# A whole transformer block as one schedule: dense units between attention steps, weights streamed tile by tile

**Trace summary.** The page is one execution under the profiler, slowest core; times in us unless marked ns, Lnnn a source line. Parts: engine busy times, 40 slices in busy tenths (PEclk is TensorE's granted clock), DMA queues, the critical chain, the costliest instruction groups (busy, mean ns, idle before and its releaser), DMA issues. The chain is left out here.

```text
span 1691.1 us, 24341 instructions
## 1 busy us (share of the span) xinstructions
PE 1487.7 (88%) x9384; PEld 1039.8 (61%) x9384; DVE 712.2 (42%) x1251; ACT 557.5 (33%) x818; POOL 218.0 (13%) x212
## 2 busy tenths in 40 slices
PE   2499999999969993799999999999366999999998
PEld 2378878788758882344444444444154888887886
DVE  6511112121244444678787787876044111111111
ACT  3621121212133331056566665666411111112120
POOL 5521120202000001000000000000121211102020
PEclk8589999999979996589999999999688999999999
DMA  5140102020146564816364453550373311010201
GB/s 168 60 159 26 50 6 68 0 74 0 50 143 175 152 179 111 93 29 95 59 99 75 76 102 59 97 78 31 102 221 135 143 34 42 13 62 6 68 0 62
DMA packets 108714, 135.20 MB, mean 80 GB/s; under 512 B 30288, under 2 KB 66848, under 8 KB 108000
## 3 DMA queue, kind: packets, MB, share of 16 engines
q1 hardware_dynamic: 99520, 101.65, 25.8%
q0 software_dynamic: 4704, 24.13, 5.1%
q10 hardware_dynamic: 4416, 8.39, 1.6%
HBM read 85.51 MB, written 48.10 MB: 79 GB/s over the span
## 5 line engine op out<-in xcount | busy, mean ns | idle before, releaser
L1076 ACT ACTIVATE a_probs<-a_pst 128x1024 f32<-128x1024 f32 (+3 forms) x384 | 296.3, 814 | 234.3 <-PE a_pst L1101 188.8
L1029 DVE TENSOR_REDUCE a_max_half<-a_psc 128x1 f32<-128x512 f32 (+2 forms) x448 | 266.3, 646 | 63.2 <-PE a_psc L1130 32.8
L1130 PE MATMUL a_psc<-a_ks,a_qs 48*128 48x512 f32 (+3 forms) x768 | 213.2, 418 | 58.4 <-DMA a_qs<-ql_scratch 38.0
L442 DVE TENSOR_TENSOR f_g<-f_sa,f_pb 128x512 f32<-128x512 f32 (+1 forms) x88 | 60.5, 687 | 430.1 <-ACT f_sa L483 430.1
L505 POOL TENSOR_TENSOR f_gl<-f_g,f_gh 128x512 fp32r<-128x512 f32 (+1 forms) x88 | 113.4, 1289 | 573.6 <-ACT f_gh L485 573.6
L483 ACT ACTIVATE f_sa<-f_pa 128x512 f32<-128x512 f32 (+1 forms) x88 | 52.6, 598 | 378.3 <-PE f_pb L526 378.3
L1152 PE MATMUL a_pst<-a_qs,a_ks 50*128 50x512 f32 (+3 forms) x768 | 163.1, 422 | 7.7 <-ACT a_probs L1076 6.7
L1130 PEld LDWEIGHTS a_psc<-a_ks,a_qs 48*128 48x128 f32 x768 | 100.8, 196 | 109.8 <-DVE a_max_half L1029 50.0
L1180 PE MATMUL a_po<-a_probs,a_vq 128*17 128x512 f32 (+3 forms) x1536 | 163.0, 496 | 0.0
L1152 PEld LDWEIGHTS a_pst<-a_qs,a_ks 50*128 50x128 f32 x768 | 73.2, 187 | 139.9 <-ACT a_probs L1076 110.9
L526 PE MATMUL f_pa<-f_xnh,w1h 128*128 128x512 f32 (+1 forms) x352 | 140.2, 398 | 2.8 <-DVE f_xnl L426 2.8
(11 more groups left out here) (158 smaller groups left out, 2275.1 us busy)
## 6 DMA issues: line engine op xcount, KB each, us to landing
a_ks<-kh_scratch SPq DMA_DIRECT2D x64, 128.0 KB, 6.9
a_qs<-qh_scratch SPq DMA_DIRECT2D x128, 64.0 KB, 6.0
o_scratch<-a_osb POOLq DMA_DIRECT2D x32, 256.0 KB, 4.7
f_res<-in_x SPq DMA_DIRECT2D x20, 256.0 KB, 2.7
f_res<-x_scratch SPq DMA_DIRECT2D x20, 256.0 KB, 2.6
f_xr<-in_x SPq DMA_DIRECT2D x18, 256.0 KB, 2.8
qxr<-x_scratch SPq DMA_DIRECT2D x18, 256.0 KB, 4.6
f_xr<-x_scratch SPq DMA_DIRECT2D x18, 256.0 KB, 2.7
```

Of the source, the lines that this page charges most:

```text
L442: nc.vector.tensor_tensor(g32[ht % 2][0:n, :], sa[ht % 2][0:n, :], pb[ht % 2][0:n, :], ALU.mult).then_inc(g_ok, 1)
L1029: nc.vector.tensor_reduce(to, scores, AX.X, ALU.max).then_inc(mx_ok, 1)
L1076: nc.scalar.activation(pr[g % 2][:, 2 * pair:2 * pair + 2, 0:width], pst[pair][:, :, 0:width], ACT.Exp, scale=SCALE).then_inc(ex_ok, 1)
L1130: last[x] = nc.tensor.matmul(outs[x][:, n, :], qs[q % RINGQ][at, i // HQ, p, i % HQ * P:(i % HQ + 1) * P], ks[q % RINGQ][at, p, half * HAL ...
```

**Starting point.**

| | before |
|---|---|
| time, median of 3 runs | 1687.44 us (1684.52 to 1729.62) |
| the profiled execution | 1692.79 us, span 1691.1 us |
| TensorE matmul (PE) busy | 1487.7 us, 88% |
| TensorE weight load (PEld) busy | 1039.8 us, 61% |
| VectorE (DVE) busy | 712.2 us, 42% |
| ScalarE (ACT) busy | 557.5 us, 33% |
| GpSimd (POOL) busy | 218.0 us, 13% |
| DMA | 135.20 MB, mean 80 GB/s |

**Reference program.**

```python
# x: (2, 1024, 512) f32; 32 heads of 16; hidden 1376; w1, w2, w3 are int4 pairs with a scale per group of 64
def ffn(x, w1, s1, w2, s2, w3, s3):
    W1, W3, W2 = dequant_q40(w1, s1), dequant_q40(w3, s3), dequant_q40(w2, s2)
    return (silu(x @ W1.T) * (x @ W3.T)) @ W2.T
def attn(x, wq, wk, wv, wo):
    q, k, v = rope(x @ wq.T), rope(x @ wk.T), x @ wv.T
    probs = softmax(causal(q @ k.T * 16 ** -0.5))      # per head
    return (probs @ v) @ wo.T
x = x + 0.5 * ffn(layernorm(x), ...)
x = x + attn(layernorm(x), ...)
x = x + 0.5 * ffn(layernorm(x), ...)                    # the same weights again
```

**Change tried.** The blocks become one static list of work items in the order of the program, in units of one PSUM bank (at most three held at once): `a`, `b`, `y` for the feed-forward products, `qk`, `v`, `o` for the projections, `turn` and `prep` for transposes. `schedule()` puts items one by one before the first quad, then some of them after each of the 192 attention steps, then the rest one by one; every engine walks the same list. First-batch attention runs beside the second half of the first feed-forward layer and its projections, second-batch attention beside the output projection and the second feed-forward layer of the first batch.

Weights are no longer kept on chip: each is prepared just ahead of its first use in one of `R = 4` slots of 1 MB, written to device memory, and streamed back for each later use. One queue (SyncE) issues the transfers in the order of the list. The transposed scores have one pair of banks instead of two, the maxima two banks instead of three, quads' keys and queries two buffers instead of three. Queries and keys are computed transposed, the rotation is done on 512 tokens at a time, and silu is formed from tanh.

```diff
+R = 4
+BANKS = 3
+GR = 5
+LEAD = 21
+LEFT = 10
+PASSES = [("f1", 0), ("f1", 1), ("q", 0), ("q", 1), ("f1", 2), ("f1", 3), ("q", 2), ("q", 3),
+          ("o", 0), ("o", 1), ("f2", 0), ("f2", 1), ("o", 2), ("o", 3), ("f2", 2), ("f2", 3)]
+GROUPS = [range(0, 4), range(4, 8), range(8, HT)]
...
+def events_of_step(g):
+    q, parts = g // NS, [[], []]
+    if g % NS == 0:
+        parts[1].append(EVENT[q * EVENTS + EVENTS - 1])
+    for part in range(2):
+        n = 2 * (g % NS) + part - 3
+        if n >= 0 and q + 1 < QUADS:
+            parts[part].append(EVENT[(q + 1) * EVENTS + n])
+    return parts
...
+def schedule():
+    weight = lambda i: {"turn": 0.2, "prep": 0.2, "prepq": 0.2}.get(ITEMS[i][0], float(ITEMS[i][0] in PE_KINDS))
...
+    spans = [(0, 80, at, early), (80, NS * BQ, early, project), (NS * BQ, NS * BQ + 7, project, project),
+             (NS * BQ + 7, STEPS, project, left)]
+    for lo, hi, a, b in spans:
+        total = sum(map(weight, range(a, b)))
+        done, i = 0.0, a
+        for g in range(lo, hi):
+            take = []
+            while (i < b and fits(take, i) and
+                   (done + weight(i) <= total * (g + 1 - lo) / (hi - lo) + 1e-6 or g == hi - 1)):
+                done += weight(i)
+                take.append(i)
+                i += 1
+            out.append(("step", g, take))
...
+    for e in ENTRIES:
+        if not e.made:
+            free = ENTRIES[e.at - R]
+            pos = [AT[u] + k for u, k in ((free.last, 1), (free.made_by, 2)) if u]
+            pos.append(AT[MAKER[e.slot].made_by] + 2)
+            add(max(pos), "slot", e)
...
+                for pos in range(len(SCHEDULE) + 6):
+                    for job in TRANSFERS.get(pos, ()):
...
+                        elif what == "slot":
+                            e = job[1]
+                            free_slot(sp, e)
+                            m = MAKER[e.slot]
+                            sp.wait_ge(slot_out[m.at % R], 16 * slot_count(m, True))
+                            sp.dma_start(slot[e.at % R][:, :].bitcast(F32), slots_far[SLOT_AT[e.slot]]
+                                         ).then_inc(slot_in[e.at % R], 16)
...
                 def scores(g, pair):
-
-                    q, (half, j, q0) = g // NS, STEPS[g % NS]
-                    width = (half + 1) * HALF - q0
+                    q, half, j, q0, width = step(g)
                     if j == 0 and pair == 0:
                         pe.wait_ge(m_in[half], 64 * (q + 1))
-                    if g > 0:
-                        pe.wait_ge(ex_ok, 2 * g - 1 + pair)
+                    if 2 * g + pair > 0:
+                        pe.wait_ge(ex_ok, 2 * g + pair)
...
-                done = units(0, upto(0) - PER_QUAD // NS)
-                for pair in range(2):
-                    scores(0, pair)
-                for g in range(QUADS * NS):
-                    for pair in range(2):
-                        if g + 1 < QUADS * NS:
-                            scores(g + 1, pair)
-                        done = units(done, upto(g) if pair == 1 else (done + upto(g) + 1) // 2)
-                    values(g)
...
+                for kind, what, items in SCHEDULE:
...
+                    elif kind == "step":
+                        parts = events_of_step(what)
+                        if what + 1 < STEPS:
+                            scores(what + 1, 0)
+                        for u in parts[0]:
+                            event(u)
+                        values(what)
+                        if what + 1 < STEPS:
+                            scores(what + 1, 1)
+                        for u in parts[1]:
+                            event(u)
+                    for i in items:
+                        if ITEMS[i][0] in PE_KINDS:
+                            unit(ITEMS[i])
```

More of the change, by code:

```diff
@@ L52 @@
 QUADS = B * H // 4
+BQ = QUADS // B
 QT = T // P
@@ new lines, in first_pass_units @@
+def first_pass_units():
+    body, tail = ffn_units(0)
+    out = [("unpack", 0, 0), ("unpack", 1, 0)] + [("stat", 0, t) for t in range(CT)] + [
+        ("var", 0), ("unpack", 0, 1), ("unpack", 1, 1), ("norm", 0, 0), ("norm", 0, 1), ("prep", 0, 0),
+        ("turn", 0, 0), ("prep", 1, 0), ("turn", 0, 1), ("norm", 0, 2), ("norm", 0, 3), ("turn", 0, 2),
+        ("turn", 0, 3), ("prep", 0, 1), ("prep", 1, 1)]
+    second = {3: (0, 1), 4: (2, 3), 6: (4, 5), 7: (6, 7), 9: (8, 9), 10: (10,)}
+    for u in body:
+        out.append(u)
+        if u[0] == "a" and u[2] + 2 < HT:
+            out += [("unpack", 0, u[2] + 2), ("unpack", 1, u[2] + 2)]
+        if u[0] == "b":
+            if u[2] < 4:
+                out.append(("unpack", 2, u[2]))
+            if u[2] + 2 < HT:
+                out += [("prep", 0, u[2] + 2), ("prep", 1, u[2] + 2)]
+            out += [("prep", 2, ht) for ht in second.get(u[2], ())]
+    return out, tail
@@ new lines, in qk_units, with with_statistics, with_turns @@
+def qk_units(n, g):
+    return [("qk", n, m, g, x) for m in "kq" for x in range(2)]
+def with_statistics(body):
+    out = []
+    for u in body:
+        out.append(u)
+        if (u[0] == "y" and u[2] == len(GROUPS) - 1 and PASSES[u[1]][0] == "f1") or u[0] == "o":
+            n = PASS["f2" if u[0] == "o" else "q", PASSES[u[1]][1]]
+            out.append(("stat", n, u[-1]))
+            if u[-1] == CT - 1:
+                out.append(("var", n))
+    return out
+def with_turns(body, n, first):
+    stages = [[("norm", n, 0), ("norm", n, 1)], [("turn", n, 0), ("norm", n, 2)], [("turn", n, 1), ("norm", n, 3)],
+              [("turn", n, 2), ("turn", n, 3)]]
+    if PASSES[n][0] == "f1":
+        stages.insert(0, [("stat", n, t) for t in range(CT)] + [("var", n)])
+    units = [i for i, u in enumerate(body) if u[0] in PE_KINDS]
+    after = {}
+    for i, s in enumerate(stages):
+        after.setdefault(units[min(first + i, len(units) - 1)], []).extend(s)
+    return [v for i, u in enumerate(body) for v in [u] + after.get(i, [])]
@@ new lines, with stream @@
+TURNS_AFTER = {0: 30, 1: 30, 2: 9, 3: 12, 4: 20, 5: 14, 6: 9, 9: 2, 10: 9, 13: 2, 14: 9}
+def stream():
+    out, tail, late = [], [], []
+    for n, (stage, c) in enumerate(PASSES):
+        own = []
+        if n == 0:
+            body, own = first_pass_units()
+        elif stage in ("f1", "f2"):
+            body, own = ffn_units(n)
+        elif stage == "q":
+            body = qk_units(n, 0) + [("v", n, t) for t in range(CT)]
+            late += qk_units(n, 1)
+            if c % 2:
+                body, late = body + late, []
+        else:
+            body = [("oprep", n, 0), ("oprep", n, 1)] + [("o", n, t) for t in range(CT)]
+        if n == 1:
+            for i, m in enumerate("kqvo"):
+                at = 6 + 9 * i
+                body[at:at] = [("prepq", m, c4) for c4 in range(KC)]
+        body[2:2] = tail
+        tail = own
+        body = with_statistics(body)
+        if n in TURNS_AFTER:
+            body = with_turns(body, n + 1, TURNS_AFTER[n])
+        out += body
+        if n in (PASS["f2", 1], len(PASSES) - 1):
+            out += with_statistics(tail)
+            tail = []
+    return out
@@ new lines, with numbers @@
+ITEMS = stream()
+PE_UNITS = [u for u in ITEMS if u[0] in PE_KINDS]
+N = {u: n for n, u in enumerate(PE_UNITS)}
+def numbers(*kinds):
+    return {u: i for i, u in enumerate(u for u in ITEMS if u[0] in kinds)}
+NUMBER = {}
+for kinds in (("norm",), ("turn",), ("prep", "prepq"), ("unpack",), ("a",), ("b",), ("v",), ("oprep",), ("var",)):
+    NUMBER.update(numbers(*kinds))
+PAIR = {(u[1], u[2], u[3]): i for i, u in enumerate(u for u in ITEMS if u[0] == "qk" and u[4] == 1)}
+LAST_X = {u[1]: N[u] for u in PE_UNITS if u[0] in ("a", "b", "qk", "v", "o")}
@@ new lines, in before, with slots_of @@
+def before(kind, u):
+    return sum(v[0] == kind for v in ITEMS[:ITEMS.index(u)])
+def slots_of(u):
+    if u[0] in ("a", "b"):
+        return [("w13", u[2])]
+    if u[0] == "y":
+        return [("w2", m) for m in sorted({ht // 2 for ht in GROUPS[u[2]]})]
+    if u[0] == "qk":
+        return [(u[2], u[3])]
+    if u[0] in ("v", "o"):
+        return [(u[0], 0), (u[0], 1)]
+    if u[0] == "prep":
+        return [("w13", u[2]) if u[1] < 2 else ("w2", u[2] // 2)]
+    if u[0] == "prepq":
+        return [(u[1], 0), (u[1], 1)] if u[1] in "qk" else [(u[1], u[2] // 2)]
+    return []
@@ new lines, with __init__ @@
+class Entry:
+    def __init__(self, at, slot, made):
+        self.at, self.slot, self.made = at, slot, made
+        self.made_by, self.last = None, None
+ENTRIES = []
+ENTRY = {}
+for u in PE_UNITS:
+    for s in slots_of(u):
+        old = [e for e in ENTRIES[-R:] if e.slot == s]
+        if not old:
+            ENTRIES.append(Entry(len(ENTRIES), s, u[0] in ("prep", "prepq")))
+            old = ENTRIES[-1:]
+        ENTRY[u, s] = old[-1]
+        if u[0] in ("prep", "prepq"):
+            old[-1].made_by = u
+        else:
+            old[-1].last = u
@@ new lines, with slot_count @@
```

(276 more changed lines are left out.)

1674 lines of the change are left out of this document (677 added, 997 removed).

**Estimate beforehand.** TensorE was taken to bound the kernel: feed-forward 728, queries, keys and values 133, output projection 44, attention 450 and transposes 43 make 1,398 us. With 25 at the start, 20, 5 and 30 more: 1,478 us, between 1,415 and 1,570.

**After the run.** Run time went up by 6.4%.

The changed kernel takes 1798.55 us (median of 4, 1790.22 to 1805.5) against 1692.9 us (median of 4): 1.064 times as long, interval 1.055 to 1.073. This ratio leaves out the one execution of the kernel before that was in a slower state, at 1729.62 us. The profiled execution took 1804.99 us, its span is 1803.2 us at a mean granted clock of 0.908 (before 0.934). A granted clock of 1.00 is 2.4 GHz, 0.50 is 1.2 GHz; the trace shows no other level.

The account below looks back on a forecast made before the run.

Parts of the forecast that it names:

- Dense products between attention steps find little idle time and mostly add up: Middle of attention: TensorE is busy 238 of 250 us at full clock, so dense work placed there adds its time.
- The prices of the dense work: Products outside attention: 2.77 us a full bank, and an estimated 0.45 us for each of about a hundred transpose groups.
- About 30 us in attention for one pair of banks and two buffers: Attention: about 30 us added for one pair of transposed-score banks instead of two and two head buffers instead of three.
- Busy share read as health: Attention: its 480 us, at the busy share of its middle, were taken to hold about 450 us of TensorE work.
- Edges covered by one stream of products, with only one start and one end left: Thin stretches: products cover idle time of 53 of 85 us at unpacking, 42 of 80 before attention, 31 of 55 at output projection.
- 20 of drag: First pass: 20 us added because each weight tile is unpacked just ahead of its use.
- The way to slower that I named: Single in-order queue: key and query waits stall TensorE about 15 us in each of 16 quads, 1,700 us; slower overall 0.04.
- The weights: 1 MB in an estimated 4 us fits 5.5 us of products: Streamed weights: 1 MB lands in an estimated 4 us, within about 5.5 us of products, if the queue isn't held up.

**Why the prediction was wrong.**

The main cause of the slowdown: attention lost its full clock. Before, it ran at a granted clock of 0.99 with 23 us of waits; in the changed kernel its steps and the dense work between them take 1,031 us where 475 + 396 = 871 were due, and these 160 us outweigh the 48 that the change does gain at its edges. To make room for dense work, three of the eight PSUM banks were taken from attention (transposed scores from two pairs to one, maxima from three banks to two). That alone is enough to lose the clock: taking just these banks in the kernel before turned attention's 475 us into 850 and its clock from 0.99 into 0.56, 2069.76 us in all against 1691.66.

In the changed kernel it isn't the whole. With no dense unit between the steps, attention there took 849 us at 0.55; with the three banks given back, 726 at 0.63; with the third buffer for keys and queries given back too, 676 at 0.70. What keeps it from 475 even then stays open; the order of the work in a step is the chief difference left. Dense units between the steps keep the clock up most of the time (0.91). How the 160 us divide between banks, order and buffers in the changed kernel itself stays open too: giving one pair back there, with one dense bank left, changed nothing (1795.55 us).

- **Dense products between attention steps find little idle time and mostly add up.** Right, and it should have been the warning: a stage that is 95% busy at full clock has little to give and a full clock to lose. The prices of the dense work held (2.77 us a bank, and 0.44 for a group of transposes, estimated at 0.45), and it did add up; what failed is the next term.
- **About 30 us in attention for one pair of banks and two buffers.** This is the step that failed. I priced the lost banks as waits, and left the clock as it was. Measured: 160 us over the 475 of before, of which some 47 are added waits and most of the rest is the clock. (In the sum's own terms it is 195 in place of 30: the sum counted attention at its work alone, 450 us; 480 us at 238 of 250 would be 457, and the trace has 449.) In three quads with few dense units beside them (949 to 1,161 us) the clock was 0.78: 212 us for three times 30.3, the pace of a quad before, and 51.6 us of dense work, 70 too many. Without any dense unit between the steps the same attention took 849 us at 0.55.
- **Busy share read as health.** TensorE was busy 777 of 835 us in the run without dense units and with two pairs of banks, 93%, and 95% before; the granted clock was 0.53 and 0.99. The page "TensorE: Matmul & The Clock Gate" of the Trainium skill, part 1, says that the default state is the throttled one and that activity releases it; in this run the 93% did not release it for most of the 835 us.
- **Edges covered by one stream of products, with only one start and one end left: 25 us at the start, 20 of drag, 5 at the end.** Too hopeful, and the second half of the miss: 50 us were forecast and 208 measured (138, 26 and 44 below). Of the 325 us between forecast and span, about 165 lie in the steps and 158 here. Ahead of the first maxima lie 267 us of dense work in 405 us: 138 lost, not 45. 39 us are waits for weight slots, 26 for unpacked weights, the clock stood at 0.89. From there to the first step 54 us of dense work and about 10 of maxima (a quad with the next quad's maxima took 30.3 us before, the last one, without, 20.6) took 90 us, 26 lost, and behind the last step 233 us took 277, 44 lost; both were priced at next to nothing. With slot loads on a queue of their own the first stretch fell by 16 us only. The remaining loss there wasn't taken apart.
- **The way to slower that I named** was the single queue, with 15 us a quad of stalls for keys and queries, and 1,700 us in all (sixteen times 15 on top of 1,478 would be 1,718). The time did end on that side, but not by that way: in the steps of the changed kernel TensorE waited 1.0 us in all for queries and 1.1 for the rows of the maxima that go with them, and taking the weights off that queue gave 14 us.
- **The weights: 1 MB in an estimated 4 us fits 5.5 us of products.** Right: 4.8 us in the median, and in the last 163 us TensorE was busy for 157 at a clock of 0.98 while the weights streamed.

**What to carry to other kernels.**

Before work is put beside a stage, ask what it takes from that stage, buffers above all: a stage that is 95% busy at full clock offers little idle time to fill, and depth taken from its buffers was paid twice here, with 87 us in the waits and 288 in the clock. Price a lost buffer by taking it from the old kernel alone; that one small edit showed 375 us here. Read the granted clock beside the busy share, for the busy share hides a halved clock.

**What the runs showed of the hardware that was not expected.**

- TensorE stayed at 1.2 GHz for long stretches while nearly always busy: 174 us at a time in the run with five banks for scores and maxima and no dense units, with 99.3 of 100 us busy in the middle of it (950 to 1,050 us). Being busy at half clock was not enough there to get the clock back, while in the kernel before the clock rose once, as attention began, and held for 457 us.
- In that run eight of the nine falls within the steps came behind waits of 2.0 to 5.4 us; in the changed kernel the clock fell at 767 us behind a single wait of 0.41 us among short steps, and in the kernel before, with the banks of the change, waits of at most 1.1 us went with a clock of 0.56.
- Beside dense products of 128 rows the clock came back soon: in the changed kernel that fall was over after one unit (5.37 us for twelve matmuls, then a step at full clock), while attention alone, in the runs without dense units, stayed down for 17 to 304 us at a time and in two of them for nearly all of its steps.
